# A two-layer graph attention kernel in split fp32r products: the order of value products and transposes on TensorE, the order of terms in the projection, and the slots of the weights' low parts

### Which function is being tuned?

```python
def layer(x, Wqkv, bqkv, Wproj, bproj, adj):        # b=128, n=64, e=512, 16 heads of 32
    qkv = (x @ Wqkv + bqkv).reshape(b, n, 3, h, dh)
    q, k, v = transpose(qkv, (2, 0, 3, 1, 4))
    scores = einsum('bhnd,bhmd->bhnm', q, k) / sqrt(32)
    scores = where(adj + eye(n) > 0, scores, finfo.min)
    attn = softmax(scores)
    y = einsum('bhnm,bhmd->bhnd', attn, v)           # back to (b, n, e)
    return y @ Wproj + bproj

x = layernorm(x + layer(x, ...L0, adj))
x = layernorm(x + layer(x, ...L1, adj))
```

### Which lines change?

In the slots with seven products and a value tile, TensorE takes the first half of the values and the transposes between S3 and S1 (the transposes came after S1, the values after them); the second half of the values now stands ahead of the attention, and S4 behind it. In plain slots without a value tile, two plain products are cut into halves around the transposes and the attention; with one, the transposes stay where they were. The projection takes all its products with the high part of y first, waits only for that part, and then takes the four with the low part. On VectorE the low parts of the summed weights are made one slot later than the high parts, ahead of `add_diff` and the sum of the probabilities and no longer just ahead of the residual; the slots of the splits, sums and loads are moved to suit. ScalarE saves S1 behind the transposed probabilities, and its splits of x change places. Group 1's x blocks are split in the order B11, B12, B21, B22.

```diff
@@ -65,6 +65,8 @@
     if group == 0:
         return B11, B12, B21, B22
+    if group == 1:
+        return B11, B12, B21, B22
     if plain(group):
         return (B11, B21, B12, B22) if plain(group - 1) else (B11, B21, B22, B12)
     if plain(group - 1):
@@ -107,16 +109,19 @@
 LATE_V = {(STAGES - 1, 0): (0, 1)}
-LATE = {(0, 0): (0, 0, SUMMED), (0, 1): (0, 1, SUMMED), (0, 2): (0, 2, SUMMED), (0, 3): (0, 3, SUMMED),
-        (STAGES - 2, 2): (1, 0, PLAIN), (STAGES - 2, 3): (1, 1, PLAIN),
+LATE = {(0, 0): (0, 0, SUMMED), (0, 1): (0, 1, SUMMED), (0, 2): (0, 2, SUMMED), (1, 0): (0, 3, SUMMED),
+        (STAGES - 2, 1): (1, 0, PLAIN), (STAGES - 2, 2): (1, 1, PLAIN),
         (STAGES - 1, 1): (1, 2, PLAIN), (STAGES - 1, 2): (1, 3, PLAIN),
         (STAGES, 2): (1, 0, SUMMED), (STAGES, 3): (1, 1, SUMMED),
         (STAGES + 1, 0): (1, 2, SUMMED), (STAGES + 1, 1): (1, 3, SUMMED)}
-SUMS_FIRST = {(0, 1): (0, 2), (0, 3): (0, 3), (STAGES + 1, 0): (1, 3)}
-SUMS_LAST = {(STAGES, 1): (1, 0), (STAGES, 2): (1, 1), (STAGES, 3): (1, 2)}
-MIX_SLOT = (2, 1)
+LOW_AT_ONCE = (STAGES - 1, 1), (STAGES - 1, 2)
+SUMS = {(0, 2): (0, 2), (0, 3): (0, 3), (STAGES, 2): (1, 0), (STAGES, 3): (1, 1), (STAGES + 1, 0): (1, 2),
+        (STAGES + 1, 1): (1, 3)}
+MIX_SLOT = (2, 2)
 def transposed(k, p):
...
@@ -550,7 +555,7 @@
                                                 stop=(kk == 1 and i == 2), skip_group_check=True)
                 last.then_inc({A12: side_ready, S3: diff_ready, A22: diff_ready}.get(e, chain_ready), 1)
-            def plain_product(r, kh, m):
+            def plain_product(r, kh, m, kks=(0, 1)):
                 group, j = r // PAIRS, r % PAIRS
                 e = ((A11, A12), (A21, A22))[m][kh]
@@ -572,11 +577,13 @@
                         pe.wait_ge(plain_saved, 2 * plain_rounds(r) - (0 if group else 2))
                 tokens = slice(B11, B12 + 1, B12 - B11) if kh == 0 else slice(B21, B22 + 1, B22 - B21)
-                for kk in range(2):
+                for kk in kks:
                     for i, (w, xs) in enumerate(((wqk_hi, x_hi), (wqk_hi, x_lo), (wqk_lo, x_hi))):
                         last = nc.tensor.matmul(plain_banks(r)[m], w[:, PLACE.get(e, e), kk, P * j:P * (j + 1)],
                                                 xs[:, tokens, kk, :], start=(kh == 0 and kk == 0 and i == 0),
                                                 stop=(kh == 1 and kk == 1 and i == 2), skip_group_check=True)
+                if kks[-1] == 0:
+                    return
                 if kh == 1:
                     last.then_inc(plain_ready, 1)
                 elif m == 1:
@@ -676,7 +683,7 @@
                 if pair in (0, LAYER_PAIRS):
                     pe.wait_ge(pw_lo_done, 2 * (pair // LAYER_PAIRS) + 2)
-                pe.wait_ge(yT_lo_done, pair + 1)
+                pe.wait_ge(yT_hi_done, pair + 1)
                 if pair >= 1:
                     pe.wait_ge(residual_done, pair)
@@ -684,9 +691,14 @@
                 pe.wait_ge(side_done, chained(min(pair + 6, ALL_PAIRS)))
                 for blk in range(BLK):
-                    for i, (w, yt) in enumerate(((wvp_hi, yT_hi), (wvp_lo, yT_hi), (wvp_hi, yT_lo))):
-                        last = nc.tensor.matmul(acc[:, 3, :], yt[:, blk, :], w[:, blk, E:2 * E],
-                                                start=(blk == 0 and i == 0), stop=(blk == BLK - 1 and i == 2))
+                    for i, w in enumerate((wvp_hi, wvp_lo)):
+                        nc.tensor.matmul(acc[:, 3, :], yT_hi[:, blk, :], w[:, blk, E:2 * E],
+                                         start=(blk == 0 and i == 0), stop=False, skip_group_check=True)
+                pe.wait_ge(yT_lo_done, pair + 1)
+                for blk in range(BLK):
+                    last = nc.tensor.matmul(acc[:, 3, :], yT_lo[:, blk, :], wvp_hi[:, blk, E:2 * E],
+                                            start=False, stop=(blk == BLK - 1), skip_group_check=True)
                 last.then_inc(proj_ready, 1)
             def mix_bias(layer, bank):
@@ -720,28 +732,31 @@
                 elif plain(k + 1):
                     plain_product(r, 0, 0)
                     plain_product(r, 0, 1)
-                    if not within:
-                        transpose_probs(pair - 1, k)
-                    plain_product(r, 1, 0)
                     if within:
+                        plain_product(r, 1, 0)
                         if pair > 0:
                             transpose_probs(pair - 1, k)
                         values(group + within[0], 0)
-                    if pair > 0:
+                        if pair > 0:
+                            attend(pair - 1, k)
+                        plain_product(r, 1, 1)
+                        values(group + within[0], 1)
+                    else:
+                        plain_product(r, 1, 0, (0,))
+                        transpose_probs(pair - 1, k)
+                        plain_product(r, 1, 0, (1,))
+                        plain_product(r, 1, 1, (0,))
                         attend(pair - 1, k)
-                    plain_product(r, 1, 1)
-                    if within:
-                        values(group + within[0], 1)
+                        plain_product(r, 1, 1, (1,))
                 elif within:
-                    for e in (A11, A12, S2, S3, S1):
+                    for e in (A11, A12, S2, S3):
                         product(r, e)
-                    if pair > 0:
-                        transpose_probs(pair - 1, k)
                     values(group + within[0], 0)
+                    transpose_probs(pair - 1, k)
+                    product(r, S1)
+                    values(group + within[0], 1)
+                    attend(pair - 1, k)
                     product(r, S4)
-                    if pair > 0:
-                        attend(pair - 1, k)
-                    values(group + within[0], 1)
                     product(r, A22)
                 else:
                     for e in (A11, A12, S2, S3):
...
@@ -950,40 +965,35 @@
                     save_chain(r, 0)
                     split_next(p == 3, B11)
                     save_chain(r, 1)
-                    split_next(p == 3, B21)
-                if seven and within:
-                    save_chain(r, 2)
-                    split_next(p == 3, T2)
+                    split_next(p == 3, B21, T2)
                 if pair > 0:
                     save_probsT(pair - 1, k)
-                if seven and not within:
+                if seven:
                     save_chain(r, 2)
                 if not drained(k):
                     exponentials(pair)
-                if seven:
-                    split_next(p == 3, T3, T1)
                 if eight:
                     save_plain(r, 0)
-                    split_next(p == 2, T2, T3)
                     split_next(p == 3, T1, T4, B11)
                 if pair > 0:
                     split_y(pair - 1, k)
                 if seven:
+                    split_next(p == 3, T3)
                     save_chain(r, 3)
+                    split_next(p == 3, T1)
                 if eight:
                     save_plain(r, 1)
                     split_next(p == 3, B21)
                 if drained(k):
                     exponentials(pair)
-                if seven:
-                    split_next(p == 3, B22, T4)
                 for half in LATE_V.get((k, p), ()):
                     split_v(1, half)
                 for t in within + behind:
                     save_values(group + t)
                 if seven:
-                    split_next(p == 3, B12)
+                    split_next(p == 3, B22, T4, B12)
                 if eight:
+                    split_next(p == 2, T2, T3)
                     split_next(p == 3, B12, B22)
                 if (k, p) in LATE:
                     split_pair(*LATE[k, p])
@@ -1171,6 +1181,9 @@
                     add_side(r)
                 if pair >= 2:
                     normalise(pair - 2)
+                in_front = divmod(pair - 1, PAIRS)
+                if in_front in LATE and in_front not in LOW_AT_ONCE:
+                    split_pair(*LATE[in_front])
                 if seven:
                     add_diff(r, 1)
                 filled = r is not None and within
@@ -1186,13 +1199,13 @@
                 for half in LATE_V.get((k, p), ()):
                     split_v(1, half)
-                if (k, p) in LATE:
+                if (k, p) in LOW_AT_ONCE:
                     split_pair(*LATE[k, p])
                 if transposed(k, p):
                     transpose_x(k + 2, transposed(k, p))
-                if k == 1 and p >= 2:
+                if k == MIX_SLOT[0] and p < 2:
                     dve.wait_ge(mixed_raw_loaded, 16)
-                    mix_bias(1, (2 * p - 4, 2 * p - 3))
+                    mix_bias(1, (2 * p, 2 * p + 1))
                 if (k, p) == MIX_SLOT:
                     finish_bias(1, acc[:, 2, :])
                 if pair > 0:
@@ -1281,8 +1294,6 @@
```

(20 more changed lines are left out.)

### What did one profiled run look like?

The page is one execution under the profiler, slowest core; times in us unless marked ns, Lnnn a source line. Parts: engine busy times, 40 slices in busy tenths (PEclk is TensorE's granted clock), DMA queues, the critical chain, the costliest instruction groups (busy, mean ns, idle before and its releaser), DMA issues.

```text
span 1829.4 us, 58304 instructions
## 1 busy us (share of the span) xinstructions
PE 1781.3 (97%) x25572; PEld 1527.5 (84%) x25572; DVE 1456.7 (80%) x1965; ACT 899.8 (49%) x1689; POOL 814.7 (45%) x776
## 2 busy tenths in 40 slices
PE   7999999999999999999999999999999999999996
PEld 6678888888888888888777888888888888888885
DVE  4779887888887888887867878888878888878887
ACT  5444554555554555554444445544545544545532
POOL 2445543445543445532225545553445553435511
PEclk9999999999999999999999999999999999999999
DMA  9132212222112222122422322212222212222111
GB/s 219 37 82 59 72 52 65 59 71 60 48 54 66 59 67 64 44 58 60 121 72 65 76 60 64 60 40 62 71 60 59 65 37 65 68 63 59 48 42 42
DMA packets 124524, 118.63 MB, mean 65 GB/s; under 512 B 8816, under 2 KB 88688, under 8 KB 124272
## 3 DMA queue, kind: packets, MB, share of 16 engines
q1 hardware_dynamic: 123632, 113.85, 24.9%
q10 hardware_dynamic: 640, 1.05, 0.3%
HBM read 81.31 MB, written 33.55 MB: 63 GB/s over the span
## 4 chain that ended last, share of the span: by engine, by line
PE 93%; DVE 2%; ACT 2%; POOL 1%; issue 1%; DMA 0%; SPq 0%; POOLq 0%; ACTq 0%; DVEq 0%
PE acc L548 33%; PE acc L605 20%; PE acc L688 19%; PE att L650 6%; PE att L637 5%; PE att L667 5%; PE acc L577 4%; PE att L605 1%; DVE wqk_lo L1028 1%; ACT v_rows L890 1%; POOL x_in L1265 0%; ACT probsT L895 0%; ACT x_hi L851 0%; DMA x_in<-in_x 0%; DVE x_res L1099 0%
## 5 line engine op out<-in xcount | busy, mean ns | idle before, releaser
L548 PE MATMUL acc<-x_hi,wqk_hi 128*128 128x256 f32 x1568 | 474.2, 302 | 6.6 <-DVE x_res L1099 6.6
L876 ACT ACTIVATE partial<-acc,bias_qkv 128x256 f32<-128x256 f32 x336 | 159.8, 476 | 584.8 <-PE acc L548 584.8
L548 PE MATMUL acc<-x_lo,wqk_hi 128*128 128x256 f32 x1568 | 443.9, 283 | 0.0
L548 PE MATMUL acc<-x_hi,wqk_lo 128*128 128x256 f32 x1568 | 441.6, 282 | 0.0
L1236 POOL TENSOR_TENSOR var_eps<-mean_var,epsilon 128x1 f32<-128x1 f32 x128 | 24.7, 193 | 934.1 <-DVE mean_var L1105 934.1
L548 PEld LDWEIGHTS acc<-x_hi,wqk_hi 128*128 128x128 f32 x1568 | 296.1, 189 | 40.9 <-DVE wqk_lo L1028 6.7
L548 PEld LDWEIGHTS acc<-x_lo,wqk_hi 128*128 128x128 f32 x1568 | 296.4, 189 | 9.4
L548 PEld LDWEIGHTS acc<-x_hi,wqk_lo 128*128 128x128 f32 x1568 | 297.0, 189 | 0.0
L1099 DVE TENSOR_TENSOR x_res<-acc,x_res 128x512 f32<-128x512 f32 x128 | 88.3, 690 | 186.0 <-PE acc L688 185.7
L1079 DVE TENSOR_REDUCE row_sum<-probs 128x16 f32<-128x1024 f32 x128 | 155.2, 1213 | 82.4 <-ACT probs L901 82.1
L890 ACT ACTIVATE v_rows<-acc 64x256 f32<-64x256 f32 x496 | 187.9, 379 | 65.9 <-PE acc L605 61.5
(11 more groups left out here) (97 smaller groups left out, 3332.8 us busy)
## 6 DMA issues: line engine op xcount, KB each, us to landing
x_res<-in_x SPq DMA_DIRECT2D x64, 256.0 KB, 2.8
hidden<-x_res SPq DMA_DIRECT2D x64, 256.0 KB, 2.2
x_in<-hidden SPq DMA_DIRECT2D x64, 256.0 KB, 4.6
x_res<-hidden SPq DMA_DIRECT2D x64, 256.0 KB, 2.7
out<-x_res SPq DMA_DIRECT2D x64, 256.0 KB, 2.2
x_in<-in_x SPq DMA_DIRECT2D x60, 256.0 KB, 5.5
w_raw<-in_L_gnn_Wqkv SPq DMA_DIRECT2D x96, 64.0 KB, 2.0
w_raw<-in_L_gnn_Wqkv SPq DMA_DIRECT2D x16, 128.0 KB, 6.0
```

Source lines behind the costliest of these rows:

```text
L548: last = nc.tensor.matmul(bank, w[:, e, kk, P * j:P * (j + 1)], xs[:, e, kk, :], start=(e in (A11, A12, S3) and kk == 0 and i == 0), stop= ...
L876: nc.scalar.activation(partial[:, step, :], chain_bank, ACT.Identity, bias=bias).then_inc(chain_saved, 1)
```

### How fast was the old version?

| what | before |
|---|---|
| median of three runs | 1831.97 us |
| the profiled execution's own time | 1831.23 us |
| its span | 1829.4 us |
| TensorE (PE) busy | 1781.3 us, 97% |
| VectorE (DVE) busy | 1456.7 us, 80% |
| ScalarE (ACT) busy | 899.8 us, 49% |
| GpSimd (POOL) busy | 814.7 us, 45% |
| PE's share of the chain that ended last | 93% |
| one slot with seven products, from its scores to the next (799.74 to 813.46 us) | 13.72 us |
| granted TensorE clock, 105 to 120 us and 1005 to 1020 us | 0.89 and 0.89 |
| granted TensorE clock, 120 to 165 us and 1400 to 1500 us | 1.00 and 1.00 |
| VectorE idle before the residual, all 128 pairs | 186.0 us |

### Did it help?

Change in run time: -0.6%.

The changed kernel takes 1822.32 us (median of 4 runs, 1820.51 to 1822.81), beside 1832.56 us before (4 runs, 1831.58 to 1835.05): a ratio of 0.994 with a 95% interval of 0.9924 to 0.9956. It is faster by 10.2 us; 23 us were forecast, and the time lies just above the range. The profiled execution's span fell from 1829.4 to 1821.0 us.

What follows compares the result with a forecast made beforehand. TensorE was taken to bound the kernel (busy 97% of the span), so only its gaps could be won: 11 us from shorter slots plus 12 us of waits around weight preparation, together 23 us, giving 1809 us, between 1801 and 1822 us.

Steps and rivals of the forecast that it cites:

- The slots of seven products become 0.10 us shorter: TensorE, S1 after S2's save: its longer first step falls together with the one after the transposes; 0.10 us in 109 slots, 11 us.
- Some 20 us of waits around the preparation of weights: TensorE's waits for residuals (6.6 us), the low part of y (8.9 us) and group 1's second block mostly go; 12 us counted.
- The lower clock behind a wait: TensorE after each of two 3.2 us residual waits: granted clock fell to 0.89, longer steps worth about another 1.4 us each.
- The slower way: S1's later save uses up VectorE's idle time; A12 waits 0.6 us in half the slots: 33 us, 1842 us; slower: chance 0.06.

### Why the prediction missed

The main cause of the missing gain: the second layer's weight sums (made by GpSimd) were moved one slot later, while ScalarE's splits of the same blocks into high parts stayed where they were. ScalarE then stands at a split whose sum is not made, and behind that split stands the save of A11, its copy of a finished product out of PSUM. So TensorE waits 7.0, 5.4 and 5.4 us in the first three slots of stage 17, the first stage of layer two in the form with seven products. These slots take 23.51, 21.22 and 20.90 us beside 13.68 us for the fourth, 24.6 us more. Stage 17 as a whole took 60.5 us before and 79.3 us after. The rest of the profiled span became 27.2 us shorter, so that 8.4 us were left, or 10.2 us between the medians. With the second layer's sums alone put back one slot earlier the stage took 60.1 us, and the kernel 1804.4 us instead of 1822.3 us.

- **The slots of seven products become 0.10 us shorter, 11 us in all, since one of two long first steps goes: right.** They fell from 13.72 to 13.60 us (the first of a stage by 0.18 us), and the 24 undisturbed stages gave 12.6 us (6.37 and 6.23 us). With the old order alone put back the kernel took 1833.8 us, 11.5 us more. One point was missed on the way: the order was taken to stand by itself, but it needs the new projection. In the new order VectorE ends the low part of y about when the projection starts (in one slot 796.33 us against 796.23 us), and with the old projection, which waits for that part, put back alone the kernel took 1853.3 us.
- **Some 20 us of waits around the preparation of weights, of which 12 are gained, the only cost being that later low parts delay the low part of y: this step failed.** It put at nothing what moving the sums would cost, and that became the largest term: stage 17 took 18.8 us more. The waits it named did go: the residual's fell from 6.6 to 0.2 us, the projection's from 8.9 to 1.4 us, and that for low parts of x from 2.5 to 1.2 us. In layer one the first slot of stage 1 fell from 18.43 to 13.67 us. But in layer two the slot with the second wait of 3.2 us went from 18.40 to 23.51 us, since the residual's wait there was replaced by a longer one for ScalarE. The moved table of sums was in the diff and was not held against the splits it feeds. The cost of the later low parts, too, fell elsewhere than was thought: with the sums put back, it was VectorE's difference for the last product (`add_diff`) that came late, by 3.1 us of waits in stage 17, and this stage took 60.1 us, hardly less than the 60.5 us before. The start up to stage 3 gave 8.6 us and stages 15 and 16 gave 5.3 us. That these 13.9 us come near the 12 is in part luck: they also hold some 1 us of shorter slots of seven products (with the old order alone put back the start took 1.1 us more) and the new order of the plain slots, which no run took apart.
- **The lower clock behind a wait, about 1.4 us each: the mechanism was right, but it ended on the wrong side of the sum.** Before, in layer one, the slot with a wait of 3.16 us took 4.6 us more than the next one, 1.4 us beyond the wait. After, the three waits add up to 17.9 us, and the three slots lost 24.6 us; part of the rest is the lower clock (0.50 granted from 995.6 to 1000.9 us), at which a step of 256 columns takes 0.21 us instead of 0.12 us.
- **The slower way, by VectorE running out of idle time before the residual: it did not come.** The idle time fell from 186.0 to 85.2 us over all pairs (to 0.23 us in a slot with transposes of x), but the product that needs the residual, A12, waited only once, for 0.2 us.

The Trainium skill, PSUM — Partial Sum Buffer, section Engine vs sequencer instructions, calls the queues of ScalarE, VectorE and GpSimd strictly first in, first out. The trace agrees for ScalarE: the save of A11 ran at 995.05 us, behind four splits of which the first had waited 5.54 us, although A11's last matmul had begun at 987.64 us.

### What carries over to other kernels?

When a producer is moved to a later slot, look up where its consumer stands in the consumer's own program, and what stands behind that consumer: an early consumer blocks everything after it, here a save that had nothing to do with weights. Go through every layer or phase of a schedule table by itself, since what a late producer costs depends on what stands behind its consumer: in a plain slot of layer one TensorE waited 1.3 us, in a slot of seven products 5.4 to 7.0 us. And try the parts of a change one at a time and not only together: here the second layer's moved sums cost 18 us, and the new projection, forecast to save a few waits alone, was what let the new slot order pay.

### What did the runs show of the hardware?

TensorE's granted clock fell to its lower level, 1.2 GHz, behind a wait of 2.12 us in a dense run of matmuls. In the kernel with the sums one slot earlier the granted clock was 1.00 from 1025.1 to 1027.2 us, during that wait, and 0.50 from 1028.4 to 1030.6 us, and the projection's matmuls there stepped 0.42 to 0.43 us instead of 0.23 us:

```profile
1028.40:1030.60 2.20, 2.20 (x8) 1.72 (x7) 2.13 (x4) 0.00 (x0) 0.00 (x0) 0.50 0.00 0
```

The columns are the stretch, its length, the busy us of TensorE, its weight loads, VectorE, ScalarE and GpSimd, then the granted clock and the DMA share and rate.

VectorE's subtraction of two operands in SBUF that makes the low part of a summed 128x256 block took 0.42 to 0.43 us where GpSimd was idle, and 0.82 to 1.50 us where GpSimd was at work (eight such blocks in each of the five kernels). The Trainium skill, SBUF — State Buffer, section Who interferes with whom, says that a VectorE instruction with two SBUF inputs contends with a GpSimd instruction that reads SBUF; these times agree with it, though no run here took GpSimd's work away.
